# Eight key/value projections of a second attention move into the tail of an earlier stage, their loads into the stage between

**Profile.** How to read it: one execution, slowest core, us unless ns; L and a number is a source line. 1 busy time by engine, 2 the same in 40 slices (tenths; PEclk the granted TensorE clock), 3 DMA queues, 4 the chain that set the end, 5 groups by cost and what they waited for, 6 DMA issues and landing times. The chain is left out here.

```text
span 997.2 us, 17352 instructions
## 1 busy us (share of the span) xinstructions
PE 917.3 (92%) x6049; PEld 760.0 (76%) x6050; DVE 440.8 (44%) x888; ACT 344.0 (35%) x535; POOL 290.4 (29%) x416
## 2 busy tenths in 40 slices
PE   5999973999995889999999984999999999999997
PEld 4888863777774778888888863888788878878886
DVE  4888874333432546666666651212222222222112
ACT  3656631333331335565566542222111112111111
POOL 4678863000003554465564320211302000202000
PEclk9999985999997959999999985999999999999999
DMA  8566544444446532433433225111003000302001
GB/s 263 180 223 223 183 139 161 163 148 155 149 150 215 182 109 75 136 101 101 135 90 92 72 80 157 32 53 51 1 11 106 11 1 12 94 1 85 1 1 42
DMA packets 53431, 104.26 MB, mean 105 GB/s; under 512 B 7955, under 2 KB 8979, under 8 KB 53235
## 3 DMA queue, kind: packets, MB, share of 16 engines
q1 hardware_dynamic: 46594, 84.33, 26.6%
q0 software_dynamic: 5120, 16.78, 5.1%
q10 hardware_dynamic: 1648, 2.23, 0.6%
HBM read 65.83 MB, written 37.49 MB: 104 GB/s over the span
## 5 line engine op out<-in xcount | busy, mean ns | idle before, releaser
L1709 DVE SCALAR_TENSOR_TENSOR d_hid<-d_pup,d_b_up,d_silu 128x512 f32<-128x512 f32 (+1 forms) x44 | 33.0, 751 | 238.2 <-PE d_pup L1638 238.2
L1599 ACT ACTIVATE d_silu<-d_pgate,d_b_gate 128x512 f32<-128x512 f32 (+1 forms) x44 | 30.3, 689 | 154.7 <-PE d_pgate L1638 154.7
L985 POOL DMA_INDIRECT c_y_in<-expert_results,y_at x32 | 32.0, 999 | 152.9 <-POOLq L98 144.9
L1570 POOL TENSOR_TENSOR d_x_res<-d_x_res,d_b_down 128x512 f32<-128x512 f32 x16 | 21.2, 1350 | 188.2 <-DMA d_x_res<-x_after_attention 188.2
L1636 PE MATMUL d_pgate<-d_nT_hi,gate_up_hi 128*128 128x512 f32 (+1 forms) x176 | 71.5, 406 | 1.4 <-DVE d_nT_lo L1698 1.4
L1606 ACT ACTIVATE d_hid_hi<-d_hid 128x512 fp32r<-128x512 f32 (+1 forms) x44 | 27.8, 632 | 125.8 <-DVE d_hid L1709 125.8
L1638 PE MATMUL d_pgate<-d_nT_hi,gate_up_lo 128*128 128x512 f32 (+1 forms) x176 | 70.3, 400 | 0.0
L1637 PE MATMUL d_pgate<-d_nT_lo,gate_up_hi 128*128 128x512 f32 (+1 forms) x176 | 70.0, 398 | 0.0
L1636 PE MATMUL d_pup<-d_nT_hi,gate_up_hi 128*128 128x512 f32 (+1 forms) x176 | 69.7, 396 | 0.0
L1668 PE MATMUL d_pdown<-d_down_hi,d_hid_hi 128*128 128x512 f32 (+1 forms) x176 | 69.5, 395 | 0.0
L1638 PE MATMUL d_pup<-d_nT_hi,gate_up_lo 128*128 128x512 f32 (+1 forms) x176 | 69.3, 394 | 0.0
(11 more groups left out here) (227 smaller groups left out, 2077.8 us busy)
## 6 DMA issues: line engine op xcount, KB each, us to landing
b_rows<-expert_rows SPq DMA_DIRECT2D x39, 256.0 KB, 2.7
expert_results<-b_result SPq DMA_DIRECT2D x39, 256.0 KB, 2.0
a_wstage<-L_ffn_W_e SPq DMA_DIRECT2D x16, 512.0 KB
c_stage<-gate_up SPq DMA_DIRECT2D x16, 344.0 KB, 3.4
a_x<-x SPq DMA_DIRECT2D x16, 256.0 KB
a_ctx_in<-ctx SPq DMA_DIRECT2D x16, 256.0 KB
x_after_attention<-a_x SPq DMA_DIRECT2D x16, 256.0 KB
c_x<-x_after_attention SPq DMA_DIRECT2D x16, 256.0 KB, 2.9
```

The lines of the kernel that those rows point to most:

```text
L985: pool.indirect_dma_start(out=y_in[:, 2 * (t % 2) + k, :], out_offset=None, in_=shared["ys"], in_offset=bass.IndirectOffsetOnAxis(ap=share ...
L1709: dve.scalar_tensor_tensor(hid[0:w, s % 2, :], pup[s % 2][0:w, :], b_up[0:w, i:i + 1], silu[0:w, s % 2, :], ALU.add, ALU.mult).then_inc(hi ...
```

**Timings so far.**

- median of 3 runs: 995.98 us (995.69 to 999.72)
- profiled execution: own time, span: 999.03 us, 997.2 us
- busy: TensorE, VectorE, ScalarE, GpSimd: 917.3, 440.8, 344.0, 290.4 us
- span of stage a, by TensorE's first and last work: up to 158 us
- stage b: from 170 us to about 312 us
- stage c: from about 323 us to about 600 us
- stage d: to the end

**Reference program.**

```python
x = x + _L0_xattn_ref(_layernorm(x), ctx_4096, ctx_4096, ...)        # stage a
x = x + _L0_ffn_ref(_layernorm(x), W_gate, b_gate, W_e, b_e)         # stage b
x = x + _L1_xattn_ref(_layernorm(x), ctx_4096, ctx_4096, ...)        # stage c
x = x + _L1_ffn_ref(_layernorm(x), ...)                              # stage d

# _L1_xattn_ref: keys and values come from ctx_4096 alone, not from x
q = (queries @ Wq).reshape(b, s, KV_HEADS, GROUP, HEAD_DIM)
k = (keys @ Wk).reshape(b, s, KV_HEADS, HEAD_DIM)
v = (values @ Wv).reshape(b, s, KV_HEADS, HEAD_DIM)
scores = jnp.einsum('bqhgd,bkhd->bhgqk', q, k) * scale
out = jnp.einsum('bhgqk,bkhd->bqhgd', softmax(scores), v).reshape(b, s, EMBED)
return out @ Wo
```

**Patch.** The first stage, the expert stage and the second attention now share their buffers: the ends of the space that the last stage's gate and up weights will fill hold the early tiles until then. Eight of the sixteen key/value projections (context tiles 8 to 15) are made in the first stage: two in each of the iterations for m = 15, 16 and 17, two behind the last matmul of the routing. ScalarE copies each out of its bank with five instructions, SyncE stores it to a DRAM tensor, and the first stage waits for the stores. The second attention loads it back while it loops, so its loop has no `make_kv`, `keep_kT` or `keep_values` any more. The expert stage has four row buffers and three result buffers in place of two and two, its loops are unrolled, and its SyncE also loads `Wk`, `Wv`, the eight early context tiles and six tiles of the residual. The early eight projections stay ahead of the loop of stage c. The gate bias, one f32 matmul before, is three bf16 ones.

```diff
 # first stage, TensorE
+            def make_late_k(i):
+                bank = kv_bank(i)
+                pe.wait_ge(ctxT_loaded[i % 3], 16 * (i // 3 + 1))
+                if i == 0:
+                    pe.wait_ge(kvw_loaded, 32)
+                    pe.wait_ge(q_kept, TILES)
+                elif i == 1:
+                    pe.wait_ge(s_shifted, TILES)
+                else:
+                    pe.wait_ge(kv_kept, i - 1)
+                rows = ctx_in[(i + 1) % 3].rearrange("p (k n) -> p k n", k=KD)
+                for k in range(KD):
+                    pe.matmul(bank[:, 0:P], wk1[:, k, :], rows[:, k, :], start=k == 0, stop=k == KD - 1)
+            def make_late_v(i):
+                bank, rows = kv_bank(i), ctx_in[(i + 1) % 3].rearrange("p (k n) -> p k n", k=KD)
+                for k in range(KD):
+                    mm = pe.matmul(bank[:, P:2 * P], rows[:, k, :], wv1[:, k, :], start=k == 0, stop=k == KD - 1)
+                mm.then_inc(kv_made, 1)
             for m in range(-1, TILES + 3):
...
+                if m == TILES:
+                    make_late_k(2)
+                    make_late_v(2)
                 if tile(m - 1):
                     project(m - 1)
+                if m == TILES - 1:
+                    make_late_k(0)
+                    make_late_v(0)
+                if m == TILES + 1:
+                    make_late_k(4)
...
+                if m in (TILES - 1, TILES):
+                    make_late_k((1, 3)[m - TILES + 1])
+                    make_late_v((1, 3)[m - TILES + 1])
+                if m == TILES + 1:
+                    make_late_v(4)
                 if tile(m):
                     make_attn(m)
                 if tile(m - 2):
                     make_logits(m - 2)
+                if m == TILES + 1:
+                    make_late_k(5)
             pe.wait_ge(seen_ready, len(GROUPS))
             pe.wait_ge(ranked, len(GROUPS))
             pe.matmul(pr[:, 0:8], ones[:, :], seenb[:, :], start=True, stop=True).then_inc(count_made, 1)
+            make_late_v(5)
+            for i in range(6, KV_LATE):
+                make_late_k(i)
+                make_late_v(i)
 # first stage, ScalarE
+            def keep_kv(i):
+                bank = kv_bank(i)
+                act.wait_ge(kv_made, i + 1)
...
+                act.activation(kv_stage[i % 2][:, 0:P], bank[:, 0:P], ACT.Copy).then_inc(kv_step, 1)
+                values = kv_stage[i % 2][:, P:KV_COLS].rearrange("p (b j r d) -> p b j r d", b=2, j=4, r=2)
+                for r in range(2):
+                    for b in range(2):
+                        made = bank[64 * b:64 * b + 64, P:2 * P].rearrange("p (j r d) -> p j r d", j=4, r=2)
+                        ins = act.activation(values[64 * r:64 * r + 64, b, :, r, 0:HD], made[:, :, r, :], ACT.Copy)
+                        ins.then_inc(kv_kept if r and b else kv_step, 1)
 # first stage, SyncE
+            def store_kv(i):
+                sp.wait_ge(kv_kept, i + 1)
+                sp.dma_start(shared["kv"][i, :, :], kv_stage[i % 2][:, 0:KV_COLS]).then_inc(kv_stored[i % 2], 16)
...
             for i in range(2):
                 sp.wait_ge(x1_stored[i], 8 * TILES)
+                sp.wait_ge(kv_stored[i], 8 * KV_LATE)
 # expert stage, SyncE
+            def load(b):
+                row = sp.value_load(table[0:1, 0, b:b + 1], min_val=0, max_val=EXPERTS * REGION - P)
+                want(sp, t_made, b - RING + 1)
+                sp.dma_start(rows[:, b % RING, :], shared["xs"][bass.ds(row, P), :]).then_inc(rows_loaded[b % RING], 16)
...
+            def prefetch(n):
+                if n == 0:
+                    sp.dma_start(late.wk, late.a["Wk"].rearrange("(k p) n -> p k n", p=P)).then_inc(late.weights_loaded, 16)
+                    sp.dma_start(late.wv, late.a["Wv"].rearrange("(k p) n -> p k n", p=P)).then_inc(late.weights_loaded, 16)
+                if n < KV_EARLY:
+                    sp.dma_start(late.ctxT[n], late.a["ctxT"][n, :, :]).then_inc(late.ctx_loaded[n], 16)
+                if 2 <= n < 2 + X_RING:
+                    sp.dma_start(late.x[:, n - 2, :], shared["x1"][n - 2, :, :]).then_inc(late.x_loaded[n - 2], 16)
 # second attention, TensorE
-            for t in range(4):
+            for t in range(6):
                 make_kv(t)
             pe.wait_ge(const_made, N_CONST)
             transpose_x(0)
-            make_kv(4)
-            make_kv(5)
+            make_kv(6)
             make_q(0)
-            make_kv(6)
+            make_kv(7)
             transpose_q(0)
-            make_kv(7)
             for m in range(TILES + 1):
...
-                if m + EARLY < TILES:
-                    make_kv(m + EARLY)
```

More of the change, by code:

```diff
@@ L111, in block_diagonal, with expert_phase, __init__, first_attention @@
     return ap[0:64, 0:64], ap[64:128, 64:128]
+KV_EARLY, KV_LATE, KV_COLS, X_RING = 8, 8, P + 16 * (HD + 1), 6
+SBUF_END = 229344
 def layer0_phase(nc, shared, a):
+    shared["layer0"] = a
+def expert_phase(nc, shared, b_e):
+    shared["b_e"] = b_e
+class LateBuffers:
+    def __init__(self, nc, stack, shared, a):
+        self.a = a
+        hi_end, lo_end = shared["gu_ends"]
+        self.ctxT = [hi_end[:, DIM * i:DIM * i + DIM] for i in range(5)] + [lo_end[:, DIM * i:DIM * i + DIM] for i in range(3)]
+        self.wk, self.wv = (lo_end[:, DIM * i:DIM * i + DIM].rearrange("p (k n) -> p k n", k=KD) for i in (3, 4))
+        self.x = stack.enter_context(nc.sbuf_tensor("late_x", [P, X_RING, DIM], F32, side="right"))
+        c = Ctx(nc, stack, "late_")
+        self.weights_loaded = c.sem("weights_loaded")
+        self.ctx_loaded = [c.sem(f"ctx_loaded{i}") for i in range(KV_EARLY)]
+        self.x_loaded = [c.sem(f"x_loaded{i}") for i in range(X_RING)]
+        stack.callback(c.clear)
+def first_attention(nc, shared, a, late):
     RING = 8
@@ L174, in layer0_phase @@
         picked_ready, summed_ready, table_step = sem("picked_ready"), sem("summed_ready"), sem("table_step")
+        bg_split, kvw_loaded, kv_made, kv_kept, kv_cleared = (sem(n) for n in ("bg_split", "kvw_loaded", "kv_made", "kv_kept", "kv_cleared"))
+        kv_step = sem("kv_step")
+        ctxT_loaded, kv_stored = [sem(f"ctxT_loaded{i}") for i in range(3)], [sem(f"kv_stored{i}") for i in range(2)]
         stack.callback(c.clear)
@@ L178, in layer0_phase @@
         x_v = a["x"].rearrange("(t b) s d -> t (b s) d", b=2)
+        hi_end, lo_end = shared["gu_ends"]
+        x = [hi_end[:, DIM * i:DIM * i + DIM] for i in range(5)] + [lo_end[:, DIM * i:DIM * i + DIM] for i in range(3)]
+        ctx_in = [lo_end[:, DIM * i:DIM * i + DIM] for i in (3, 4)] + [ctx_own[:, :]]
+        wk1, wv1 = (xn[:, i, :].rearrange("p (k n) -> p k n", k=KD) for i in range(2))
+        kv_stage = (qT, kT)
+        moved = lo_end[:, 5 * DIM:5 * DIM + 16 * TILES].rearrange("p (t e) -> p t e", e=8)
         c_v = a["ctx"].rearrange("(t b) s d -> t (b s) d", b=2)
@@ L184, in want, with kv_bank, expert_weights @@
                 eng.wait_ge(semaphore, value)
+        def kv_bank(i):
+            return (pq, ps)[i % 2]
         def tile(t):
             return 0 <= t < TILES
+        def expert_weights(t):
+            cols = slice(1024 * (t // 2), 1024 * (t // 2) + 1024)
+            return [half[:, cols] for half in ((shared["gu_hi"], shared["gu_lo"]), shared["ex23"])[t % 2]]
         def group_ending(t):
@@ L247, in _ @@
                     load_weights(m + 1)
+                if m == TILES - 2:
+                    load_ctxT(1)
                 if tile(m - 1):
                     store_x1(m - 1)
+                if m == TILES - 2:
+                    load_kv_weights()
+                    load_ctxT(2)
+                if m == TILES - 1:
+                    load_ctxT(3)
+                    store_kv(0)
+                    load_ctxT(4)
+                    store_kv(1)
+            for i in range(2, KV_LATE):
+                if i + 3 < KV_LATE:
+                    load_ctxT(i + 3)
+                store_kv(i)
             sp.wait_ge(front_zeroed, 16)
@@ L379, in _ @@
                     exponent(m)
+                    if m == TILES - 1:
+                        keep_kv(0)
                     keep_probT(m)
@@ L386, in _ @@
                     norm_x(m + 2)
+                if m == TILES - 1:
+                    keep_kv(1)
+                if m == TILES:
+                    keep_kv(3)
+            for i in range(4, KV_LATE):
+                keep_kv(i)
         @block.tensor
@@ L396, in make_k @@
                 for j in range(4):
-                    mm = pe.matmul(pk[:, P * j:P * j + P], ctx_in[:, t % 3, P * j:P * j + P], wk[:, :], start=True, stop=True)
+                    mm = pe.matmul(pk[:, P * j:P * j + P], ctx_in[t % 3][:, P * j:P * j + P], wk[:, :], start=True, stop=True)
                 mm.then_inc(k_made, 1)
@@ L404, in make_v @@
                 want(pe, x1_ready, t - 1)
-                pe.matmul(pvy[:, :], wv[:, :], ctx_in[:, t % 3, :], start=True, stop=True).then_inc(v_made, 1)
```

(139 more changed lines are left out.)

176 lines of the change are left out of this document (83 added, 93 removed).

**After the run.** Faster: a run takes 1.7% less time than it did.

The changed kernel takes 980.94 us (median of 4 runs, 979.48 to 983.04) beside 997.69 us for the kernel before (4 runs, one more than above): a ratio of 0.9834, with a 95% interval of 0.9801 to 0.9866. Its profiled execution took 983.04 us, its span is 981.3 us.

What follows compares the result with a forecast made beforehand. TensorE was taken to bound the second attention's loop. The terms -14 - 9 - 5 + 8 = -20 us gave 976 us; the forecast was 975 us, 8 times in 10 between 958 and 988.

Steps and rivals of the forecast that it cites:

- The loop: Second attention's loop: the eight projections leaving it save TensorE 15 us, little else waits in their place; -14 us.
- The expert stage: Expert stage: four row buffers take most of the 5.9 us of waits for rows beyond the opening one; -5 us.
- the wait of 5.9 us: Expert stage of the kernel before: TensorE's waits for rows beyond the opening one, 17.9 - 12.0 = 5.9 us.
- The start of the second attention: Second attention's start: Wv loaded earlier removes waiting, but the gather and Wq still come after the experts; -9 us.
- The tail of the first stage: End of the first stage: added projections, 1.9 us per sixteen records at full clock, about 3.8 at half, cost +8 us.
- The slow rival: Whole kernel: half clock holds, tail costs about 30 us, loads collide, second attention's start gains nothing; 1002 us, slower 0.05.

**Why the prediction was right, and where its terms were off.**

The kernel became faster by 1.66%, to 980.94 us where 975 us were forecast with a range of 958 to 988. "Faster" was given 0.88; the interval of the ratio, 0.9801 to 0.9866, lies below 1, and all of it is a gain of less than 2%.

The main cause is that eight key/value projections left the loop of the second attention, which TensorE bounds: an iteration with one took 15.63 us, without it 13.84 to 13.86 us, 1.79 us each and 14.3 us for eight. Most of that was lost again to a wait that the change uncovered: from its first to its last scores the loop became only 8.8 us shorter. The expert stage gave nearly as much, 7.7 us, and the second attention's first scores came 5.2 us sooner after the experts' end; the first stage's tail grew by 3.7 us. Another 2.1 us were lost outside these terms, 2.4 us of it between the last scores and the last stage's first gate product, in a stretch whose length varies from 37.1 to 42.6 us between the profiles of changed kernels.

That the sum came out near, a forecast of -20 us for -15.9 us in the traces, is in part luck. The loop fell 5.2 us and the start of the second attention 3.8 us short of the forecast, the expert stage was 2.7 us and the tail 4.3 us better, and these errors nearly cancel.

- *The loop, forecast as -14 us because "little else waits in their place": this step failed.* The matmuls saved were right, 14.3 us. But at 13.86 us per iteration TensorE was ahead of a round that takes about 15 us: the gate/up load waits for GpSimd's last subtraction, the store of a residual tile stands behind it in SyncE's queue, the next tile's load waits for that store, and GpSimd for that load. Iterations 6 to 11 took 94.3 us for 6 x 13.86 = 83.2 us, a loss of 11.1 us: 3.8 us in the three with waits for residual rows, 7.4 us in the three behind them, at a lower clock. With the gate/up load put behind the stores in SyncE's queue the loop became 11.0 us shorter again and the kernel took 968.56 us (ratio 0.9682); in the kernel before the same reordering gave nothing that could be told from zero (ratio 0.9989, 0.9959 to 1.0019), because iterations of 15.63 us hid the round. The profile before had a sign of it: GpSimd waited 56.2 us for residual tiles in that loop. The sign is no proof, for with the new order GpSimd still waited 37.1 us and TensorE lost nothing. Of the loop's sum about 4 us go the other way: iterations 0 and 1 took 30.6 us for 38.3 us, and two projections explain only 3.6 us of that. They ran at a granted clock of 0.90 and 0.78, for 0.70 and 0.76 before, and in the kernel before they took 32.4 us in another profile; so this part is not a sure gain of the change.
- *The expert stage, forecast as -5 us from four row buffers: the size was near, the reason wrong.* It was -7.7 us. With two buffers put back the stage's transposes took 124.6 us, for 123.4 to 124.8 us with four and 131.0 us in the kernel before. The rows had been late because each row load followed, in SyncE's queue, a store that waits for a result: by 1.3 to 1.9 us with the loops rolled. With the loops written out, two buffers and the stores three blocks behind as before, the row load followed after 1.07 us and TensorE did not wait; but where loads for the second attention stood between the two it followed after 2.15 us, and a block took 3.8 us. The new order, stores six blocks behind, removed the wait and made room for those loads. The size was probably also low because the wait of 5.9 us was read from matmul records alone, whose modelled ends can cover part of a gap: from 180 to 300 us these show 4.3 us of waits before the transposes, the weight loads 10.2 us of idle time before the same ones.
- *The start of the second attention, forecast as -9 us: it gave 5.2 us.* The gap of 11.3 us before its first projections fell to 4.6 us, but the first scores then needed 27.8 us in place of 26.3 us. The gather of expert results is issued 5.1 us after the last expert matmul in both kernels, and the normalised rows come from it; TensorE still waited 3.6 us for them (4.4 us before), after six projections in place of four, and its clock over those 27.8 us was 0.80 and then 0.75, for 0.85 and 0.86 before.
- *The tail of the first stage, forecast as +8 us: it cost 3.7 us.* The projections were priced between the full clock and the half clock that the tail had shown. They filled TensorE's gaps and the clock stayed at 1.00 and 0.96 between 140 and 160 us, where it had been 0.57 and 0.50; so the old matmuls of the tail became faster as well. With the projections left out the clock fell to 0.83 and 0.56, the last routing matmul came only 0.4 us sooner, less than its spread between profiles, and the experts' first rows 2.8 us sooner. Ahead of that routing matmul stand five projections and the keys of a sixth, 88 records, not six whole ones.
- *The slow rival, 1002 us, did not come, and its sum was wrong.* It had the half clock hold, the tail cost about 30 us and the start of the second attention gain nothing; with the loop's 14 us that gives 995.98 - 14 + 30 = 1012 us, and 1007 us even with the 5 us of the expert stage kept. The tail cost 3.7 us, at a clock of 1.00 and 0.96.

**What to carry to other kernels.**

Before work is taken from the engine that bounds a loop, add up the next slowest round of that loop, through queues and buffers too. An engine that waits several microseconds in every iteration for the same transfer is a reason to add up its round, here about 15 us beside the 13.86 us that TensorE needed; the wait alone does not tell, since 37.1 us of it cost nothing once the order was changed. In an in-order queue, put a transfer that others wait for ahead of one that itself waits for the end of the iteration. And price work that fills gaps on TensorE at the clock that it may bring about, not only at the clock of the gaps: here the clock was 0.96 with the work and 0.56 without it.

**What the runs showed of the hardware.**

In the changed kernel's second attention, waits of TensorE of only 1.1 to 2.2 us, once in two iterations, were each followed by an iteration at a mean clock of 0.80 to 0.89 that took 1.9 to 3.5 us longer, more than the wait itself. With the gate/up load behind the stores the waits were gone, and the clock stayed at 1.00 through the same iterations. The Trainium skill tells in "TensorE: Matmul & The Clock Gate", section "HAM oscillation — how this bites in real kernels", of a loop in which a wait for a transfer throttles the clock each time. The rows here agree in that, at means of 0.89, 0.89 and 0.80; but that example's waits last about 3 to 5 us, and here 1.1 to 2.2 us were enough.

The opening iterations of that loop show how much a kernel's time can vary with the clock: in three profiles of the kernel before, two of them with the reordering that does not touch these iterations, iterations 0 and 1 took 38.3, 32.4 and 38.3 us with the same instructions, at a granted clock of 0.70 and 0.76, 0.80 and 1.00, 0.70 and 0.76.
